# A third of a bit-search's counts moved from VectorE to ScalarE, the last attention batch finished in halves, and one expert's low weight parts taken in quarters

## The chip, the cores and the metric

The kernel runs on one core of one Trainium2 chip. The metric is the device time of one execution in microseconds (us); the figure for a kernel is the median of several executions. The traces come from one further execution, recorded by the hardware profiler. PE is TensorE (PEld its weight loads), DVE is VectorE, ACT is ScalarE, POOL is GpSimd and SP is SyncE, which only issues transfers here.

## The reference: what is computed

A block in two stages for 16 sequences (batches) of 112 tokens with 256 features. The first is a gated cross attention, the second a mixture of 8 experts in which every expert chooses its own tokens.

```python
# stage 1, per batch: 375 context rows and the 112 tokens are the keys, the tokens are the queries; 8 heads of 64
q = l2norm(latents @ Wq) * q_scale;  k = l2norm(kv_input @ Wk) * k_scale;  v = kv_input @ Wv
attn = softmax(where(mask, q @ k.T * 8, -max));  out = layer_norm(concat(attn @ v) @ Wo)
x = x + tanh(g_xattn) * out
# stage 2, over all 1792 tokens
S = sigmoid(layernorm(x) @ Wg).T                # 8 x 1792
G, I = top_k(S, 448)                            # each expert's 448 best tokens
hid = gelu(x2[I] @ W1 + b1);  out = (hid @ W2 + b2) * G[..., None]
x = x + tanh(g_ffn) * scatter_add(out at I)
```

## The kernel before, in words

**Products.** Most weights and activations are held as two parts, a high part (`ACT.Copy` into a float32r tile, on ACT) and a low part (the source less the high part, on DVE), and `products` issues three matmuls for each product. So every weight needs a `high` step on ACT and then a `low` step on DVE.

**Order.** Each engine has its own instruction list, written out by hand; semaphores tie the lists together and nothing reorders them. Attention is a pipeline over slots: at slot `s`, batch `s` has its scores and softmax done, batch `s-1` its last heads, context and output projection, and batch `s-2` its gate logits. Four last slots are written out in `finish(a, b, c, d)`, which are slots 14 to 17. Batch 15's last two heads are thus in slot `c` (`k = -1`), and its gate logits in slot `d`.

**The end of batch 15.** For a head, ACT scales the probabilities (`scale_p`), PE transposes them (`transpose_p`) into PSUM tile `bankP`, and ACT copies them out (`empty_p`, into `pT`). `attend` multiplies two pairs of heads with V into `bankO`; `high_o` (ACT) and `low_o` (DVE) split that context; `project_out` multiplies with Wo into `bankV`. Then DVE takes mean and variance (`out_stats`), POOL the inverse root, DVE adds the residual (`out_rows`), takes mean and variance again (`gate_stats`, tile `mv_g`), POOL takes that inverse root (`gate_rstd`), DVE normalises (`gate_norm`), PE transposes (`transpose_x2`), ACT copies (`empty_t`), PE forms 8 gate logits per token (`gate_logits`) and ACT copies them (`empty_logits`). In the same stretch ACT makes the high parts of the first expert's W1 and W2 (`first_high1`, `first_high2`, in halves), and DVE, behind `gate_norm(d)`, the low parts, each in one instruction of 128x2048 (`low_w2_first`, `low_w1_first`).

**The search.** DVE then copies all logits to `tied`, PE transposes them to `score` (128 rows: batch by expert, 112 columns), and the threshold of each expert is searched in 16 rounds, two bits a round. A round is a closed circle: three counts on DVE of how many values reach each of three candidates (`hit`, with the sums into `count`), one small matmul that adds the counts of all batches of an expert (`bankO`), a comparison with 448 (`reached`), and the next candidates (`cand`).

```python
for n in range(TRIES):                                    # TRIES = 3
    last = nc.vector.tensor_scalar(hit[:, n, :], values, cand[:, n:n + 1], None, ALU.is_ge, ALU.add,
                                   accum_out=count[:, n:n + 1])
```

After the search, ties are settled, places numbered, and a one-hot product (`hot`, `find`) gives the row numbers (`ids`), from which POOL gathers the first expert's 448 tokens in four indirect transfers (tile `ex`). PE runs 26 idle matmuls (`warm(26)`) in between. Then the experts follow, 8 in a chain.

**Weight transfers.** SP loads W1 and W2 of the next expert (1 MB each) into `raw1` and `raw2`, each as soon as the low part of the present one has been taken (`w1_low`, `w2_low`), W1 first.

## Time and profile before

| | |
|---|---|
| runs | 728.62, 731.31, 729.86 us |
| median | 729.86 us |
| the profiled execution | 727.47 us, of which the span of the engines is 725.70 us |
| PE busy | 664.2 us, 92% of the span |
| DVE busy | 569.3 us, 78% |
| ACT busy | 501.2 us, 69% |
| POOL busy | 349.9 us, 48% |
| PE's share of the chain that ended last | 85% |
| DVE's share of it | 7% |

The shares are means over stages that differ. Attention lasts from 0 to about 485 us of the span, the search and what follows it to about 537 us, the experts to the end. Times below are counted from the start of the span. A duration in the rows is an instruction's own; the next one on the same engine can start before it ends, so what an instruction costs its engine is the distance between two starts.

### The profile page before, as it was taken

What the parts mean: (1) busy time and instruction counts of PE and PEld (TensorE: products, weight loads), DVE (VectorE), ACT (ScalarE), POOL (GpSimd) and SP (SyncE); (2) the same over time, 40 slices, a digit from 0 to 9 for tenths busy, and PEclk for the clock granted to TensorE, in tenths of its full rate; (3) what the DMA queues carried; (4) which work ended last, traced back from release to release, by engine and by line L of the source; (5) the groups of instructions that cost most, each with busy time, mean ns of one, the idle gap of its engine ahead of it and who ended that gap; (6) DMA issues with size and microseconds to landing.
All of it is one profiled execution on the core that took longest, in us unless ns stands there. A gap on an engine that the chain in (4) does not pass through costs nothing.

```text
span 725.7 us, 15902 instructions
## 1 busy us (share of the span) xinstructions
PE 664.2 (92%) x4735; PEld 549.0 (76%) x4735; DVE 569.3 (78%) x1551; ACT 501.2 (69%) x1018; POOL 349.9 (48%) x382
## 2 busy tenths in 40 slices
PE   7899999999999999999999999941299999999993
PEld 7667877877777778778778777730289999999993
DVE  7888888888888888889888877458758887778770
ACT  2679888989989989889889899950015544455530
POOL 1644564654654645546546536131043466555633
PEclk9999999999999999999999999985579999999998
DMA  7310140110101100101100000013012465545522
GB/s 206 110 36 1 29 163 14 37 36 24 34 20 39 34 19 28 46 13 34 46 13 6 19 13 8 14 39 117 0 33 90 100 163 156 153 102 132 124 26 27
DMA packets 29894, 41.80 MB, mean 58 GB/s; under 512 B 3488, under 2 KB 23904, under 8 KB 29856
## 3 DMA queue, kind: packets, MB, share of 16 engines
q1 hardware_dynamic: 24224, 33.99, 15.1%
q0 software_dynamic: 5632, 7.34, 6.1%
q8 instruction: 19, 0.31, 0.2%
q14 instruction: 19, 0.16, 0.1%
HBM read 33.98 MB, written 7.34 MB: 57 GB/s over the span
## 4 chain that ended last, share of the span: by engine, by line
PE 85%; DVE 7%; issue 2%; ACT 1%; DMA 1%; POOL 1%; SPq 0%; POOLq 0%; DVEq 0%; ACTq 0%
PE bankK L410 21%; PE bankV L410 20%; PE bankS L410 11%; PE bankO L1932 7%; PE bankP L1916 7%; PE bankS L1906 7%; PE bankT L1882 4%; DVE hit L1619 2%; PE bankT L1837 2%; PE bankT L1891 1%; DMA lat_w<-in_L_xattn_ln_l_b_dram 1%; PE bankO L2175 1%; PE bankT L2194 1%; DVE cand L1627 1%; PE bankT L1964 1%
## 5 line engine op out<-in xcount | busy, mean ns | idle before, releaser
L525 POOL TENSOR_TENSOR rnorm<-ss_max,minus_half 122x8 f32<-122x8 f32 (+1 forms) x80 | 134.9, 1686 | 6.7
L410 PE MATMUL bankV<-even 128*122 128x512 f32 x384 | 105.3, 409 | 0.0
L410 PE MATMUL bankK<-even 128*122 128x512 f32 x366 | 99.8, 408 | 1.0 <-DVE even L1315 0.5
L1248 DVE CUSTOM_DVE_ANT_0 prob<-bankS,nm 112x488 f32<-112x488 f32 x128 | 82.3, 661 | 18.1 <-PE bankS L1906 15.6
L633 POOL DMA_INDIRECT ex<-tokens_scratch,idx x32 | 48.1, 1504 | 96.3 <-issue 73.0
L523 POOL TENSOR_SCALAR ss_max<-ss 122x8 f32<-122x8 f32 (+1 forms) x80 | 27.9, 349 | 133.2 <-DVE ss L1213 133.1
L772 ACT ACTIVATE prob<-prob,least 112x488 f32<-112x488 f32 x128 | 90.3, 708 | 1.0 <-DVE least L1248 0.8
L779 ACT ACTIVATE prob<-prob,rden 112x488 f32<-112x488 f32 x128 | 84.2, 706 | 0.0
L410 PEld LDWEIGHTS bankK<-even 128*122 128x122 f32 x366 | 63.8, 185 | 22.5 <-issue 6.2
L786 ACT ACTIVATE pT<-bankP 122x448 f32<-122x448 f32 x128 | 69.5, 543 | 15.4 <-PE bankP L1916 13.3
L1213 DVE TENSOR_REDUCE ss<-sq 122x8 f32<-122x512 f32 (+1 forms) x80 | 54.7, 684 | 30.7 <-ACT sq L735 29.6
L410 PEld LDWEIGHTS bankV<-even 128*122 128x122 f32 x384 | 66.4, 185 | 13.1
L1916 PE MATMUL bankP<-ident,prob 112*122 112x112 f32 x512 | 71.7, 262 | 1.7 <-ACT pT L786 1.6
L1119 ACT ACTIVATE hid<-bankS,bT 128x448 f32<-128x448 f32 x64 | 40.7, 636 | 41.0 <-PE bankS L410 34.0
L1916 PEld LDWEIGHTS bankP<-ident,prob 112*122 112x122 f32 x512 | 56.5, 140 | 16.1 <-issue 9.1
L652 POOL DMA_INDIRECT out_dram<-y,idx_y x32 | 48.9, 1529 | 32.3 <-DVE y L1744 15.5
L1906 PE MATMUL bankS<-kT,qT 64*112 64x488 f32 x384 | 58.9, 411 | 0.0
L735 ACT ACTIVATE sq<-bankK 122x512 f32<-122x512 f32 (+1 forms) x76 | 45.5, 599 | 18.0 <-PE bankK L410 17.7
L1932 PE MATMUL bankO<-pT,V 122*64 122x112 f32 x1024 | 56.1, 262 | 0.7 <-ACT pT L786 0.7
L1932 PEld LDWEIGHTS bankO<-pT,V 122*64 122x64 f32 x1024 | 49.3, 137 | 8.7 <-issue 5.5
L743 ACT ACTIVATE kraw<-bankK 122x512 f32<-122x512 f32 (+1 forms) x76 | 45.7, 602 | 0.0
L1231 DVE TENSOR_TENSOR kn<-kraw,rnorm 122x512 f32<-122x512 f32 x64 | 43.7, 683 | 1.5 <-POOL rnorm L525 1.5
(241 smaller groups left out, 1444.4 us busy)
## 6 DMA issues: line engine op xcount, KB each, us to landing
raw<-in_L_ffn_W_dram SPq DMA_DIRECT2D x16, 1024.0 KB, 5.8
ctx_in<-in_ctx_dram SPq DMA_DIRECT2D x16, 375.0 KB
x_in<-in_x_dram SPq DMA_DIRECT2D x16, 112.0 KB
x_res<-in_x_dram SPq DMA_DIRECT2D x16, 112.0 KB, 2.1
out_dram<-x SPq DMA_DIRECT2D x16, 112.0 KB, 1.9
tokens_scratch<-x SPq DMA_DIRECT2D x16, 112.0 KB, 1.9
raw<-in_L_xattn_Wkv_dram SPq DMA_DIRECT2D x2, 512.0 KB, 8.6
mask<-in_mask_BxS_bk_dram SPq DMA_DIRECT2D x1, 656.2 KB, 8.8
```

The costliest lines, as they stand in the source:

```text
L410: mm = nc.tensor.matmul(out, lhs(a), rhs(b), start=first and n == 0, stop=last and n == 2)
L525: nc.gpsimd.tensor_tensor(rnorm[0:rows, m, :], ss_max[0:rows, m, :], minus_half[0:rows, 0:H], ALU.pow).then_inc(rn_done, 1)
L633: nc.gpsimd.indirect_dma_start(ex[:, par, t, :], None, tokens[:, :], bass.IndirectOffsetOnAxis(ap=idx[:, par, t:t + 1], axis=0), bounds_ch ...
L652: nc.gpsimd.indirect_dma_start(out_rows[:, :], bass.IndirectOffsetOnAxis(ap=idx_y[:, par, t:t + 1], axis=0), y[:, par, t, :], None, bounds ...
L772: nc.scalar.activation(prob[:, h % 4, :], prob[:, h % 4, :], ACT.Exp, bias=least[:, h:h + 1], scale=-1.0, accum_out=den[:, par, h:h + 1]). ...
L779: nc.scalar.activation(prob[:, h % 4, :], prob[:, h % 4, :], ACT.Copy, scale=rden[:, h:h + 1]).then_inc(scaled, 1)
L786: nc.scalar.activation(pT[0:KR, h, :, :], bankP[0:KR, 0:KT * S].rearrange("p (t s) -> p t s", t=KT), ACT.Copy).then_inc(p_free, 1)
L1213: nc.vector.tensor_reduce(ss[0:rows, m, :], sq[0:rows, m % 2, :].rearrange("p (h d) -> p h d", h=H), AX.X, ALU.add).then_inc(ss_done, 1)
L1248: nc.vector.tensor_tensor_reduce(prob[:, h % 4, :], bankS[0:S, h % 2, 0:KP], nm[:, par, :], 1.0, MIN_START, ALU.add, ALU.min, least[:, h:h ...
L1906: last = nc.tensor.matmul(bankS[0:S, side, 0:KP], qT[rows, par, a, pair, :], kT[rows, par, k, pair, :], start=(n == 0), stop=(n == 2), til ...
L1916: last = nc.tensor.transpose(bankP[0:KR, t * S:(t + 1) * S], prob[:, h % 4, t * KR:(t + 1) * KR], ident[0:S, 0:S])
L1932: last = nc.tensor.matmul(bankO[rows, pair * S:(pair + 1) * S], V[0:KR, par, t, h * DH:(h + 1) * DH], pT[0:KR, h, t, :], start=(t == 0), s ...
```

## The change

**The search.** Two counts stay on DVE. The third is made by ACT: `Sign` of value plus a negated candidate, summed over the row. The third candidate is therefore kept with a minus sign (`step`, `drop` and the first `cand` likewise), and its sum of signs is compared with 2*448-1792 instead of 448, by way of a tile `needed`; the comparison becomes a `scalar_tensor_tensor`. ACT waits for the candidates (`cand_done`), and PE for the counts of both engines (`counted`, `signs_done`). ACT's 16 instructions stand behind its sigmoid.

**Batch 15.** Odd heads are transposed into `bankK`, even ones into `bankP`, so that a head waits for the copy of the head before the last one. The last two pairs of heads go to `bankS` with a hand-over each; the context is split in two halves, and the projection is made in two halves. ACT's copies of W1 stand behind the context's copies and no longer between them. On DVE, batch 13's gate steps move ahead of the last `divide`; POOL adds residual and bias early. For batch 15, the transpose takes the centred rows (`gate_center`, into `y_o`), and the inverse root is applied when the logits are copied (`last_logits`). PE gets 3, 8 and 2 idle matmuls (`warm`) around the last logits.

**Low parts.** W1's and W2's low parts are taken in four pieces of 128x512 each. W1's stand: one ahead of `out_stats(c)`, three ahead of `tied`. W2's stand: one behind `eqT`, three between `hot(0)` and `ids(0, 0, 0)`.

```diff
+        def p_bank(slot, k, h):
+            if not slot.steady and slot.s + k == B - 1 and h % 2:
+                return bankK
+            return bankP
...
@@ gpsimd, finish
                 residual(a)
+                residual_and_bias(b)
+                residual_and_bias(c)
+                gate_rstd(b)
                 output_rstd(b)
-                residual_and_bias(b)
-                gate_rstd(b)
                 gate_rstd(c)
-                residual_and_bias(c)
                 output_rstd(c)
                 gate_rstd(d)
...
@@ scalar
+            def high_o_last(slot, part):
+                b, _, _ = slot.at(-1)
+                wait_for(act, pv_done, H * b + 4 * part + 4)
+                wait_for(act, wo_full, b)
+                cols = slice(2 * part, 2 * part + 2)
+                bank = bankS[:, 0, :] if part else bankO
+                nc.scalar.activation(oT[:, 0, cols, :], pieces(KI, S)(bank)[:, cols, :], ACT.Copy).then_inc(o_high, 1)
...
+            def last_logits(slot):
...
+                nc.scalar.activation(logits[:, bass.ds(b * E, E)], bankT[bank][0:S, 0:E], ACT.Copy,
+                                     scale=rstd_g[:, par:par + 1]).then_inc(t_free[bank], 1)
...
                 empty_p(c, -1, 6)
+                empty_p(c, -1, 7)
+                high_o_last(c, 0)
+                empty_t(b, "x2T", x2T[:, :, :], pieces(KD, S))
+                high_o_last(c, 1)
                 first_high1(0)
-                empty_p(c, -1, 7)
-                high_o(c)
+                empty_logits(b)
                 first_high1(1)
-                empty_t(b, "x2T", x2T[:, :, :], pieces(KD, S))
-                empty_logits(b)
-                first_high2(0)
                 empty_t(c, "x2T", x2T[:, :, :], pieces(KD, S))
                 empty_logits(c)
+                first_high2(0)
+                empty_t(d, "x2T", x2T[:, :, :], pieces(KD, S))
+                last_logits(d)
                 first_high2(1)
-                empty_t(d, "x2T", x2T[:, :, :], pieces(KD, S))
-                empty_logits(d)
...
+            for i in range(BITS):
+                values = hi_f if i < BITS // 2 else lo_f
+                act.wait_ge(cand_done, round_no(i))
...
+                    nc.scalar.activation(sign[:, :], values[:, :], ACT.Sign, bias=cand[:, TRIES - 1:TRIES],
+                                         accum_out=count[:, TRIES - 1:TRIES]).then_inc(signs_done, 1)
...
@@ vector
+            def gate_center(slot):
...
+                nc.vector.tensor_scalar(y_o[:, :], x1[:, par, :], mv_g[:, par, 0:1], None, ALU.subtract).then_inc(xc_done, 1)
+
+            def low_w1_first(k):
+                wait_for(dve, w1_high, k // 2 + 1)
+                cols = slice(k % 2 * FF // 2, (k % 2 + 1) * FF // 2)
+                last = nc.vector.tensor_tensor(even1[:, 1, k // 2, cols], raw1[:, k * FF // 2:(k + 1) * FF // 2],
+                                               even1[:, 0, k // 2, cols].bitcast(F32), ALU.subtract)
...
+                gate_stats(b)
+                gate_norm(b)
                 divide(c, -1, 3)
                 out_stats(b)
                 out_rows(b)
-                gate_stats(b)
+                low_o_last(c, 0)
                 gate_stats(c)
-                low_o(c)
-                gate_norm(b)
+                low_o_last(c, 1)
                 gate_norm(c)
+                low_w1_first(0)
                 out_stats(c)
                 out_rows(c)
                 gate_stats(d)
+                gate_center(d)
                 gate_norm(d)
-                low_w2_first()
-                low_w1_first()
+                for k in range(1, 4):
+                    low_w1_first(k)
...
                 for i in rounds:
+                    dve.wait_ge(cand_done, round_no(i))
                     with nc.allow_low_precision(reason="counts up to 112 are exact"):
-                        for n in range(TRIES):
+                        for n in range(TRIES - 1):
                             last = nc.vector.tensor_scalar(hit[:, n, :], values, cand[:, n:n + 1], None, ALU.is_ge,
                                                            ALU.add, accum_out=count[:, n:n + 1])
...
-                    link(nc.vector.tensor_scalar(reached[:, :], bankO[:, 0:TRIES], float(CAP), None, ALU.is_ge, ALU.add,
-                                                 accum_out=passed[:, :]))
...
+                    link(nc.vector.scalar_tensor_tensor(out=reached[:, :], in0=bankO[:, 0:TRIES], scalar=0.0, in1=needed[:, :],
+                                                        op0=ALU.add, op1=ALU.is_ge, accum_out=passed[:, :]))
...
             nc.vector.tensor_copy(eqT[:, :], bankP[0:S, 0:P // 2].bitcast(BF16)).then_inc(eqT_copied, 1)
+            low_w2_first(0)
             dve.wait_ge(prefix_full, 1)
...
             hot(0)
+            for k in range(1, 4):
+                low_w2_first(k)
             ids(0, 0, 0)
...
@@ tensor
+            def attend_last(slot, pair):
+                b, par, _ = slot.at(-1)
+                wait_for(pe, neg_done, H * (b + 1))
+                wait_for(pe, p_free, H * b + 2 * pair + 2)
+                attend_pair(bankS[:, 0, :], par, pair).then_inc(pv_done, 2)
...
                 attend(b, 0, 0)
+                transpose_x2(b)
                 transpose_p(c, -1, 6)
                 transpose_p(c, -1, 7)
-                attend(c, -1, 1)
-                project_out(c)
-                transpose_x2(b)
+                attend_last(c, 2)
+                attend_last(c, 3)
+                project_last(c, 0)
                 gate_logits(b)
+                project_last(c, 1)
                 transpose_x2(c)
+                warm(3)
                 gate_logits(c)
-                transpose_x2(d)
+                warm(8)
+                transpose_centered(d)
+                warm(2)
                 gate_logits(d)
...
             for i in range(BITS):
                 pe.wait_ge(counted, i + 1)
+                pe.wait_ge(signs_done, i + 1)
```

The lists of the engines show three places. The first is on PE, from the last two heads of batch 15 to the output projection, `bankV<-wo,oT`. Before:

```order
L1916 MATMUL bankP<-ident,prob 122x112 [waits p_free,scaled]
L1916 MATMUL bankP<-ident,prob 122x112 x3
L1916 MATMUL bankP<-ident,prob 122x112 [waits p_free,scaled]
L1916 MATMUL bankP<-ident,prob 122x112 x3
L1932 MATMUL bankO<-pT,V 64x112 [waits p_free]
L1932 MATMUL bankO<-pT,V 64x112 x15
L410 MATMUL bankV<-wo,oT 112x256 [waits v_free,wo_free,o_low,wo_low]
L410 MATMUL bankV<-wo,oT 112x256 x11
L1956 MATMUL bankT0<-ident,x2 128x112 [waits t_free0,x2_done]
L1956 MATMUL bankT0<-ident,x2 128x112
```

Now, with the same starting point:

```order
L1994 MATMUL bankP<-ident,prob 122x112 [waits p_free,k_free,scaled]
L1994 MATMUL bankP<-ident,prob 122x112 x3
L1994 MATMUL bankK<-ident,prob 122x112 [waits p_free,k_free,scaled]
L1994 MATMUL bankK<-ident,prob 122x112 x3
L2002 MATMUL bankS<-pT,V 64x112 [waits p_free,neg_done]
L2002 MATMUL bankS<-pT,V 64x112 x7
L2002 MATMUL bankS<-pT,V 64x112 [waits p_free,neg_done]
L2002 MATMUL bankS<-pT,V 64x112 x7
L424 MATMUL bankV<-wo,oT 112x256 [waits wo_free,o_low]
L424 MATMUL bankV<-wo,oT 112x256 x5
L2073 MATMUL bankT1<-wg,x2T 112x8 [waits t_free1,t_free0,small_in]
L2073 MATMUL bankT1<-wg,x2T 112x8
L424 MATMUL bankV<-wo,oT 112x256 [waits o_low]
L424 MATMUL bankV<-wo,oT 112x256 x5
```

The context of the pairs now lands in `bankS` with a wait for each pair, and the projection's twelve matmuls are two groups of six with their own wait for `o_low`, with batch 13's logits in between; batch 13's transpose has moved ahead of the heads.

The second place is on DVE, from batch 15's second statistics (`stat_g`, `mv_g`) to `tied`. Before:

```order
L1294 BN_STATS stat_g<-x1 112x6 [waits x2_done,x1_done]
L1297 BN_AGGR mv_g<-stat_g 112x2 [waits g_stat]
L1308 TENSOR_SCALAR x2<-x1,mv_g,rstd_g 112x256 [waits t_full0,x2_out1,g_rstd]
L1352 TENSOR_TENSOR even2<-raw2,even2 128x2048 [waits w2_high]
L1346 TENSOR_TENSOR even1<-raw1,even1 128x2048 [waits w1_high]
L1597 TENSOR_SCALAR tied<-logits 112x128 [waits t_free1,t_free0]
```

Now:

```order
L1336 BN_STATS stat_g<-x1 112x6 [waits x2_done,x1_done]
L1339 BN_AGGR mv_g<-stat_g 112x2 [waits g_stat]
L1400 TENSOR_SCALAR y_o<-x1,mv_g 112x256 [waits g_mv]
L1350 TENSOR_SCALAR x2<-x1,mv_g,rstd_g 112x256 [waits t_full0,x2_out1,g_rstd]
L1406 TENSOR_TENSOR even1<-raw1,even1 128x512 [waits w1_high] x3
L1664 TENSOR_SCALAR tied<-logits 112x128 [waits t_free1,t_free0]
```

The 128x2048 piece of W2 is gone from here, that of W1 has shrunk to three quarters, and the centring stands ahead of the instruction that waits for `g_rstd`.

The third place is on DVE, from the one-hot rows of expert 0 (`onehot`) to its row numbers (`idx`). Before:

```order
L1684 TENSOR_TENSOR onehot<-slot_ids,row_no 112x896 x2
L1723 COPY idx_f<-bankO 112x4 [waits id_full]
L1725 SCALAR_TENSOR_TENSOR idx<-bankO,idx_f 112x4 [waits v_exp]
```

Now:

```order
L1755 TENSOR_TENSOR onehot<-slot_ids,row_no 112x896 x2
L1414 TENSOR_TENSOR even2<-raw2,even2 128x512 [waits w2_high] x3
L1794 COPY idx_f<-bankO 112x4 [waits id_full]
L1796 SCALAR_TENSOR_TENSOR idx<-bankO,idx_f 112x4 [waits v_exp]
```

Three quarters of W2's low part stand ahead of the instruction that waits for `id_full`.

## Rows read from the trace of the kernel before

**Rows 1.** Windows: busy us of each engine, PE's clock, transfers' share, GB/s.

```profile
480.00:500.00 20.00, 4.09 (x22) 2.85 (x22) 15.80 (x67) 4.98 (x10) 4.52 (x9) 0.57 0.39 131
```

**Rows 2.** PE in order of time: start, us, line, instruction, count, [idle before].

```profile
473.75 0.57 PE L1916 MATMUL bankP<-ident,prob 112*122 112x112 f32 x4 [0.72 <-ACT pT L786]
475.03 1.75 PE L1932 MATMUL bankO<-pT,V 122*64 122x112 f32 x32 [0.72 <-ACT pT L786]
478.14 1.64 PE L410 MATMUL bankV<-wo,oT 128*112 128x256 f32 x12 [1.35 <-issue]
```

**Rows 3.** ACT in order of time, the end of attention.

```profile
471.28 1.28 ACT L779 ACTIVATE prob<-prob,rden 112x488 f32<-112x488 f32 x2
...
473.50 1.05 ACT L800 ACTIVATE even<-raw 128x1024 fp32r<-128x1024 f32 x1
474.45 0.54 ACT L786 ACTIVATE pT<-bankP 122x448 f32<-122x448 f32 x1
476.83 0.54 ACT L795 ACTIVATE oT<-bankO 128x448 fp32r<-128x448 f32 x1 [1.85 <-PE bankO L1932]
...
486.76 0.18 ACT L720 ACTIVATE logits<-bankT 112x8 f32<-112x8 f32 x1 [1.02 <-PE bankT L1964]
```

**Rows 4.** DVE in order of time: an instruction of 512 columns; the end of attention.

```profile
447.11 0.68 DVE L1231 TENSOR_TENSOR kn<-kraw,rnorm 122x512 f32<-122x512 f32 x1
447.71 0.17 DVE L1256 RECIPROCAL rden<-den 112x2 f32<-112x2 f32 x1
...
479.81 0.43 DVE L1261 BATCH_NORM_STATS2 stat_o<-bankV 112x6 f32<-112x256 f32 x1 [1.13 <-PE bankV L410]
...
482.95 0.18 DVE L1297 BATCH_NORM_AGGREGATE mv_g<-stat_g 112x2 f32<-112x6 f32 x1 [0.16 <-DVE stat_g L1294]
484.24 0.41 DVE L1308 TENSOR_SCALAR x<-x,mv_g,rstd_g 112x256 f32<-112x256 f32 x1 [1.10 <-POOL rstd_g L562]
484.57 2.28 DVE L1352 TENSOR_TENSOR even<-raw,even 128x2048 fp32r<-128x2048 f32 x1
...
488.97 0.56 DVE L1597 TENSOR_SCALAR tied<-logits 112x128 f32<-112x128 f32 x1
```

**Rows 5.** DVE in order of time, one round of the search.

```profile
494.03 0.22 DVE L1627 SCALAR_TENSOR_TENSOR cand<-step,passed,ahead 128x3 f32<-128x3 f32 x1
494.28 0.33 DVE L1619 TENSOR_SCALAR_CACHE_REDUCE hit<-hi_f,cand 128x112 f32<-128x112 f32 x1
...
494.54 0.32 DVE L1619 TENSOR_SCALAR_CACHE_REDUCE hit<-hi_f,cand 128x112 f32<-128x112 f32 x1
...
495.40 0.16 DVE L1625 TENSOR_SCALAR_CACHE_REDUCE reached<-bankO 128x3 f32<-128x3 f32 x1 [0.21 <-PE bankO L2150]
...
495.61 0.22 DVE L1627 SCALAR_TENSOR_TENSOR cand<-step,passed,ahead 128x3 f32<-128x3 f32 x1
```

**Rows 6.** ACT in order of time: an instruction with an accumulator; the sigmoid.

```profile
460.18 0.69 ACT L772 ACTIVATE prob<-prob,least 112x488 f32<-112x488 f32 x1
460.78 0.19 ACT L772 ACTIVATION_READ_ACCUMULATOR prob<-prob,least 112x1 f32 x1
...
488.31 0.31 ACT L1080 ACTIVATE sig<-logits 112x128 f32<-112x128 f32 x1
```

**Rows 7.** DVE in order of time, after the search.

```profile
520.30 0.16 DVE L1646 COPY earlier<-bankO 128x1 f32<-128x1 f32 x1 [0.37 <-PE bankS L2158]
...
528.38 0.16 DVE L1723 COPY idx_f<-bankO 112x4 f32<-112x4 f32 x1 [1.01 <-PE bankO L2175]
```

**Rows 8.** PE in order of time, the idle matmuls before the experts.

```profile
528.18 8.87 PE L1820 MATMUL bankK<-ident 128*128 128x128 f32 x52
```

**Rows 9.** Chain that ended last: start, us, what; the last gather of expert 0.

```profile
534.35 2.73 DMA ex<-tokens_scratch,idx
```

**Rows 10.** The tile of the gathered tokens: time from issue to landing.

```profile
DMA to landing us min/median/max: 2.7/4.3/8.6
```

**Rows 11.** Page, transfers: the expert weights, KB each, us to landing.

```profile
raw<-in_L_ffn_W_dram SPq DMA_DIRECT2D x16, 1024.0 KB, 5.8
```

113 lines of the change are left out of this document (81 added, 32 removed).

## The prediction, made before the changed kernel had run

> **What bounds the kernel now.** I read the windows first, then the chain of waits, then each engine in order of time from 440 to 540 us. PE is the bound of attention and of the experts, but not of what lies between. From 480 to 500 us it is busy for 4.09 of 20 us at a granted clock of 0.57, while DVE is busy for 15.80 [rows 1]. Between about 470 and 537 us the program is one thread of hand-overs, and every change here is made in or beside it. So I cost it as a latency, link by link. Whatever shortens the thread should arrive at the end undiminished, since the experts' chain starts from it. The one thing outside the thread that can move is a weight transfer.
>
> **Batch 15, up to its projection.** ACT scales heads 6 and 7 from 471.28, in 1.28 us, so head 7 is scaled at 472.56 [rows 3]. What leads there (exponentials on a full ACT) is not changed. Before, PE waits 0.72 us for ACT's copy of head 6 and transposes head 7 only at 473.75; ACT's copy of it stands behind a 1.05 us copy of W1 and starts at 474.45; PE starts both pairs at 475.03 and ends them at 476.78 [rows 2, 3]. With two banks, head 7 is transposed from about 472.6 to 473.1, ACT copies it in 0.54 us to about 473.65, the pair of heads 4 and 5 is multiplied meanwhile, and only the last pair, half of 1.75 us, follows: 474.6. That is 2.2 us earlier. The hand-over from context to projection costs 1.35 us before (478.14 less its wait) [rows 2] for a whole tile on ACT (0.54) and one on DVE. For half tiles I take 1.0, an estimate; it can't be above 1.35, nor much below 0.7, since two starts and a wait each stay. Of the projection's 1.64 us [rows 2] only half follows: 0.82. The first half and batch 13's logits fill the gap. The projection ends near 476.5 instead of 479.8, so 3.3 us earlier.
>
> Not all of it counts, because DVE has `gate_norm(c)` and a quarter of W1 in front of `out_stats(c)`. Batch 14's `gate_stats` stands behind the first half's low part, so it ends near 475.0. From the end of `mv_g` (482.95 + 0.18 = 483.13) to `gate_norm` the trace has 1.1 us through POOL [rows 4], so `gate_norm(c)` starts near 476.05 and frees DVE at 476.4. An instruction of 512 columns costs DVE 0.60 us from start to start (447.11 to 447.71) [rows 4]. So `out_stats(c)` starts at 477.0 to 477.1 instead of 479.81: **-2.7 us**. Bounds: -1.7, if ACT's copy of W1, which that quarter waits for, comes a copy (1.05) late, and -3.3, if nothing is in the way. POOL's early bias removes a wait of batch 14 only, which has slack, and batch 13's gate steps on DVE fill the time before the last exponential has ended.
>
> **From `mv_g` to `tied`.** Before this takes 488.97 - 483.13 = 5.84 us: 1.1 for POOL, then `gate_norm`, then 4.4 us of low parts, the first of them at 484.57 [rows 4]. The logits themselves were copied at 486.76 + 0.18 = 486.94 [rows 3], 2.0 us before `tied`. Now DVE needs 1.1 for POOL (the centring hides in it), 0.33 for `gate_norm` (484.24 to 484.57) and three quarters, 1.80: 3.25 us. The other branch, centring, transpose, copy, logits, copy, took 486.94 - 484.65 = 2.3 us from the end of `gate_norm`, and starts 0.5 us after `mv_g`: 2.8 us. DVE is last: 5.84 - 3.25 = **-2.6 us**. The inverse root that now leaves the thread of the logits thus saves nothing beyond what DVE allows, and the idle matmuls cost nothing as long as they end before DVE does. Later in the program 26 of them, 52 records, take 8.87 us, 0.34 each with the clock partly low [rows 8]; eight are at most about 3 us behind `gate_logits(c)` at about 478, so done near 481 when the centred rows come. If they are late by 1 us, the branch has 3.8 against 3.25 and the gain is 2.0. Bounds: -1.6 to -3.
>
> **The search.** A round is 495.61 - 494.03 = 1.58 us, a closed circle [rows 5]. Counts start 0.26 us apart (494.28, 494.54), and one goes: 16 x 0.26 = **-4.1 us**, if ACT is not later than DVE's two. DVE's second count ends about 0.03 + 0.26 + 0.32 = 0.61 us after the candidates, its sum slightly later. ACT's count has no row. The nearest in width is the sigmoid, 128 columns in 0.31 without an operand as bias; with such a bias and 488 columns an exponential has 0.69, and its sum is read from 0.60 to 0.79 after its start [rows 6]. So the count and its sum take between 0.41 and 0.79; being of the sigmoid's width, I take 0.47, and 0.05 for the start, an estimate from DVE's own next count, which follows the candidates by 0.03 (494.25 to 494.28). 0.52 is below 0.61, and ACT is hidden. At the upper end, 0.84 would cost 0.2 us a round, and the search would give 1.3 instead of 4.1. The comparison with its second operand has 0.16 before [rows 5]; another form of the same width, the one that makes `cand`, has 0.22, so between 0 and 0.06 a round, 0 to 1.0 us; I take 0, as its scalar is no operand. The engines' lists keep one table load ahead of the sigmoid and none among the 16 counts. ACT's late copy of W2 (1.05) and the sigmoid end well before the first round.
>
> **W2's quarters.** The first stands where DVE waited 0.37 us for PE [rows 7]; 0.60 less that is **+0.2**. The other three, 1.80 us, stand in a wait of 1.01 us before `idx_f` [rows 7]: **+0.8**. Not nothing: the gathers start from `idx`. W2's low part itself is needed only in expert 0's second product. Bounds: 0.9 to 1.3 together.
> The page "VectorE: DVE Perf Modes" of the Trainium skill (The TRN2 errata) speaks against cutting: every instruction pays its fixed cost again, by its formula 691 ns for 512 columns of `tensor_tensor`. The row agrees on the duration (0.68), but the next instruction starts after 0.60. With 0.69 a piece, the seven pieces in the thread would cost 0.6 us more and the sum would be 0.6 less.
>
> **The gathers.** W2 of expert 1 is loaded when W2's low part is taken, so before it lay ahead of the search and now it starts about 1 us before POOL's gathers. It takes 5.8 us [rows 11]. The last gather is issued at 534.35 and lands in 2.73 us [rows 9]; over all experts gathers take 2.7 to 8.6 us, median 4.3 [rows 10]. As the load would be done when the last gather is issued, some 6 us later, I take **+0.2**; bounds 0 and +4.5 (the fourth being then as slow as a bad one, part of it before its turn). PE's 26 idle matmuls start from `find(0)` as before, so PE would wait about 1 us more behind them.
>
> **Sum.** -2.7 - 2.6 - 4.1 + 0.2 + 0.8 + 0.2 = -8.2 us. The profiled execution took 727.47 us, so the changed one would take 719.3. That execution is 2.4 us under the median of the runs, 729.86; I put the change on the median: **721.7 us**.
>
> **Rivals.**
> *ACT sets the round.* For it: the exponential's 0.79, and that ACT waits anew for each round. Against it: four times the columns in that row. The search gives 1.3, and with the dearer comparison 0.3; the sum is -5.4 to -4.4: 724.4 to 725.5 us.
> *The gathers meet the W2 load.* For it: the median landing of 4.3. Against it: the last gather comes late. At the median, +1.6: 723.1; at the bound, 726.0 us. The page "DMA: Bandwidth & Descriptors" of the Trainium skill (Issuing engines are not separate DMA queues) says that transfers of SP and POOL interleave on the same 16 engines; the spread of the landings agrees with it.
> *The tail gives half.* DVE still stands between, the copies of W1 on ACT come late, or the idle matmuls hold PE at the low clock. -2.7 instead of -5.3: 724.3 us.
> *Slower: a table for each count.* If `Sign` had ACT load a table each time, a load lies between 486.94 and 488.31 in the rows, 1.37 us [rows 3, 6]; ACT's path is 0.05 + 1.37 + 0.47 = 1.89 against some 0.68, a round has 2.53 us, and the search costs 15.2 us more than before instead of giving 4.1: +11.1, 741 us. It decides against the change from 0.5 us a round above the forecast (8.2/16). Against it: the list has no such load.
>
> **How the numbers follow.** A measurement here tells about 0.5%, 3.6 us, from no change. Forecast within 1.5 us: 0.63. ACT sets the round: 0.10. Gathers delayed by 1.5 us or more: 0.10. Half of the tail: 0.11. A table for each count, or a round as long for another reason: 0.03. More gained than forecast by 1.5 us: 0.03. The range, 718.0 to 725.8, takes in the rivals of the same sign and leaves out the slow one and what is at the far ends. Faster by over 0.5% is all but two of them piled up, and the slow one: 0.90; within 0.5%, two rivals together: 0.06; slower 0.04.
>
> **What would show it.** Rounds of 1.32 us; PE's small matmul waiting for DVE, not ACT, and if it is ACT, the second case holds. `out_stats(c)` at 477.1 and `tied` at 483.7, with DVE's quarters directly ahead of it. `idx_f` without a wait, 0.8 us later than the search alone would put it. The last gather's landing near 2.7 to 3.0 us. Attention up to 470 us and the experts' stage should be of the same length; if either has moved by over 1 us, I have missed something.

## The result, and the profile after

The changed kernel took 720.62, 721.35, 719.94 and 718.29 us, a median of 720.28; the kernel before, run beside it, 729.51 (728.62 to 731.31). The ratio is 0.9878 with a 95% interval of 0.9858 to 0.9899: faster by 1.2%. The forecast was 721.7, with a range of 718.0 to 725.8. The profiled execution took 720.62 us with a span of 718.8. So the profiles differ by 6.9 us of span and the medians by 9.2: the execution profiled before was 2.0 us under its median, that of after 0.3 above. What follows splits the 6.9; executions of one kernel differ by up to 2 us in attention alone (`out_stats(c)` starts anywhere from 475.40 to 477.47 in three profiles of the changed kernel), so only differences inside the thread count.

This table is my own, made from start times in the two traces. A link is named by the step that ends it.

| link | before | after | difference | forecast |
|---|---|---|---|---|
| start of `out_stats(c)` | 479.81 | 477.47 | -2.34 | -2.7 |
| end of `mv_g` to `tied` | 5.84 | 3.38 | -2.46 | -2.6 |
| `tied` to the first count | 3.73 | 2.68 | -1.05 | 0 |
| first count to `eqT` | 27.00 | 23.36 | -3.64 | -4.1 |
| `eqT` to `idx_f` | 8.68 | 9.53 | +0.85 | +1.0 |
| `idx_f` to the tokens on PE | 8.74 | 9.11 | +0.37 | +0.2 |
| the rest, to the end of the span | 188.6 | 190.0 | +1.4 | 0 |

(`out_stats(c)` to `mv_g` is 0.04 longer.) The page and the stretch of [rows 1], after; columns as there:

```profile
PE 667.1 (93%) x4761; PEld 552.5 (77%) x4761; DVE 565.3 (79%) x1529; ACT 508.7 (71%) x1051; POOL 349.7 (49%) x382
...
480.00:500.00 20.00, 3.87 (x24) 2.42 (x22) 15.68 (x96) 7.62 (x24) 3.81 (x7) 0.59 0.22 71
```

**The tail of batch 15.** PE in order of time, to be read against [rows 2]:

```profile
472.32 0.60 PE L1994 MATMUL bankP<-ident,prob 112*122 112x112 f32 x4
472.91 0.60 PE L1994 MATMUL bankK<-ident,prob 112*122 112x112 f32 x4
473.44 1.78 PE L2002 MATMUL bankS<-pT,V 122*64 122x112 f32 x32
...
476.28 0.95 PE L424 MATMUL bankV<-wo,oT 128*112 128x256 f32 x6
...
478.32 2.03 PE L1893 MATMUL bankK<-ident 128*128 128x128 f32 x16
481.37 0.41 PE L2057 MATMUL bankT<-ident,y_o 112*128 112x112 f32 x2 [1.02 <-DVE y_o L1400]
```

The second transpose (472.91) has no wait behind the first any more, since it has a bank of its own. The projection's second half starts at 476.28 and ends at about 477.2, where [rows 2] has 479.8 for the whole. The idle matmuls (478.32) end 1.02 us before the centred rows come at 481.37: they are in nobody's way. DVE, against [rows 4]:

```profile
477.47 0.42 DVE L1303 BATCH_NORM_STATS2 stat_o<-bankV 112x6 f32<-112x256 f32 x1
...
480.61 0.18 DVE L1339 BATCH_NORM_AGGREGATE mv_g<-stat_g 112x2 f32<-112x6 f32 x1 [0.16 <-DVE stat_g L1336]
480.95 0.37 DVE L1400 TENSOR_SCALAR y_o<-x,mv_g 112x256 f32<-112x256 f32 x1 [0.16 <-DVE mv_g L1339]
482.04 0.41 DVE L1350 TENSOR_SCALAR x<-x,mv_g,rstd_g 112x256 f32<-112x256 f32 x1 [0.72 <-POOL rstd_g L576]
482.37 1.89 DVE L1406 TENSOR_TENSOR even<-raw,even 128x512 fp32r<-128x512 f32 x3
484.17 0.22 DVE L1664 TENSOR_SCALAR tied<-logits 112x128 f32<-112x128 f32 x1
```

`out_stats(c)` follows a quarter of W1 by 0.60 (476.87 to 477.47). The centring, 0.37 at 480.95, lies in POOL's 1.1 us; three quarters start at 482.37, and `tied` at once behind them. The logits were copied by ACT at 482.92 to 483.19, a microsecond earlier, so DVE is last, as forecast.

**The search**, against [rows 5]. ACT first, then DVE, one undisturbed round, then PE's totals in it:

```profile
484.15 1.28 ACT L1110 ACT_TABLE_LOAD   x1
...
489.87 0.39 ACT L1116 ACTIVATE sign<-hi_f,cand 128x112 f32<-128x112 f32 x1 [0.85 <-DVE cand L1696]
490.16 0.19 ACT L1116 ACTIVATION_READ_ACCUMULATOR sign<-hi_f,cand 128x1 bf16 x1
```

```profile
489.61 0.22 DVE L1696 SCALAR_TENSOR_TENSOR cand<-step,passed,ahead 128x3 f32<-128x3 f32 x1
...
490.12 0.33 DVE L1688 TENSOR_SCALAR_CACHE_REDUCE hit<-hi_f,cand 128x112 f32<-128x112 f32 x1
...
490.74 0.16 DVE L1694 SCALAR_TENSOR_TENSOR reached<-bankO,needed 128x3 f32<-128x3 f32 x1 [0.21 <-PE bankO L2265]
...
490.95 0.22 DVE L1696 SCALAR_TENSOR_TENSOR cand<-step,passed,ahead 128x3 f32<-128x3 f32 x1
```

```profile
490.52 0.19 PE L2265 MATMUL bankO<-count,same_e 128*128 128x3 bf16 x1 [1.15 <-DVE hit L1688]
```

A round lasts from 489.61 to 490.95, 1.34 instead of 1.58 us. From the end of `cand` (489.83) ACT's sum takes until 490.35, 0.52 us, and DVE's second count until 490.45, 0.62: ACT is hidden, by 0.1 us, and PE waits for DVE. The only table load (484.15) stands ahead of the sigmoid. The comparison (490.74) takes 0.16 as before.

**DVE beside POOL.** What I had not forecast stands ahead of the search. DVE and POOL of the changed kernel:

```profile
485.24 0.22 DVE L1669 TENSOR_SCALAR fold<-score 128x112 int32<-128x112 int32 x1
485.49 0.28 DVE L1670 TENSOR_TENSOR key<-score,fold 128x112 int32<-128x112 int32 x1
...
486.18 0.44 DVE L1673 TENSOR_SCALAR hi_f<-half_i 128x112 f32<-128x112 int32 x1
...
487.36 0.35 DVE L1692 TENSOR_TENSOR ahead<-cand,drop 128x3 f32<-128x3 f32 x1
...
487.93 0.57 DVE L1696 SCALAR_TENSOR_TENSOR cand<-step,passed,ahead 128x3 f32<-128x3 f32 x1
```

```profile
485.92 0.62 POOL L687 CAST carry<-sig 112x128 bf16<-112x128 f32 x1 [3.92 <-ACT sig L1110]
...
487.90 0.59 POOL L683 TENSOR_TENSOR rest<-rest,carry 112x128 f32<-112x128 f32 x1
```

And both in the kernel before:

```profile
490.84 0.69 DVE L1603 TENSOR_TENSOR key<-score,fold 128x112 int32<-128x112 int32 x1
```

```profile
490.82 0.59 POOL L669 TENSOR_TENSOR rest<-rest,carry 112x128 f32<-112x128 f32 x1
```

`fold` and `key` take 0.22 and 0.28, while POOL does nothing. Once POOL's carry steps start at 485.92, `hi_f` takes 0.44, `ahead` 0.35 instead of 0.16 and `cand` 0.57 instead of 0.22. In the trace of before the carry steps lay from 488.78 to 492.0, over `tied` (0.56, [rows 4]), `fold` (0.42), `key` (0.69) and `half_i` (0.52). The change made DVE's thread earlier than the sigmoid's, so most score steps got out of POOL's way (-1.05) and the first round into it (+0.35). How much of it does is not fixed: in the three profiles of the changed kernel `tied` to the first count takes 2.68, 2.60 and 3.33 us and the stretch to `eqT` 23.36, 23.35 and 23.10. In the third, POOL's steps fall on `half_i` (0.59) and `hi_f` (0.63), and the first round is stretched to 1.42 only. Together the two links take 26.04, 25.95 and 26.43 us.

**Behind the search**, against [rows 7]:

```profile
510.35 0.68 DVE L1414 TENSOR_TENSOR even<-raw,even 128x512 fp32r<-128x512 f32 x1
510.95 0.15 DVE L1717 COPY earlier<-bankO 128x1 f32<-128x1 f32 x1
...
517.93 1.89 DVE L1414 TENSOR_TENSOR even<-raw,even 128x512 fp32r<-128x512 f32 x3
519.74 0.15 DVE L1794 COPY idx_f<-bankO 112x4 f32<-112x4 f32 x1
```

The first quarter of W2 costs its 0.60, and a wait of 0.37 before `earlier` is gone; the three others (517.93) push `idx_f` to 519.74, without a wait. PE from there, against [rows 8]; the chain's last gather, against [rows 9]; and the clock by windows of 2 us:

```profile
518.84 8.71 PE L1893 MATMUL bankK<-ident 128*128 128x128 f32 x52
528.85 0.61 PE L2300 MATMUL bankP<-ident,ex 112*128 112x112 f32 x4 [1.30 <-DMA ex<-tokens_scratch,idx]
...
531.44 11.44 PE L424 MATMUL bankS<-exT,even 128*128 128x448 f32 x48 [0.81 <-DVE exT L1775]
```

```profile
525.71 3.10 DMA ex<-tokens_scratch,idx
```

```profile
528.00:530.00 2.00, 1.15 (x15) 1.15 (x16) 0.00 (x0) 0.44 (x2) 0.00 (x0) 1.00 0.01 4
530.00:532.00 2.00, 1.19 (x15) 1.09 (x14) 1.76 (x7) 1.82 (x3) 0.00 (x0) 0.81 0.00 0
532.00:534.00 2.00, 2.00 (x7) 1.80 (x6) 1.93 (x4) 0.00 (x0) 1.16 (x2) 0.50 0.00 0
```

The idle matmuls last from 518.84 to 527.55. The last gather takes 3.10 us of the chain up to its landing, where [rows 9] has 2.73; over all experts gathers take 2.7 to 8.8 us from issue to landing, median 4.3, as before [rows 10]. PE waits 1.30 us for the gathered tokens, where it did not wait before, and 0.81 for their high parts. In the windows the granted clock is 1.00 (2.4 GHz), then 0.81, then 0.50 (1.2 GHz) from 532 to 534, although PE is busy again. The first expert's 48 matmuls on `bankS` take 11.27 us up to the next transposes instead of 10.20. The first 24 of them in the kernel before:

```profile
539.70 5.09 PE L410 MATMUL bankS<-exT,even 128*128 128x448 f32 x24 [0.80 <-DVE exT L1704]
```

### The profile page after: what moved, and what is told of

It reads as the page before. It is cut to its first block, busy times and chain, and to the rows that moved or that the text cites. A ratio compares the mean times of both kernels' runs of the same rounds, so it can differ in the third digit from the quotient of the medians.

```text
span 718.8 us, 15986 instructions
## 1 busy us (share of the span) xinstructions
PE 667.1 (93%) x4761; PEld 552.5 (77%) x4761; DVE 565.3 (79%) x1529; ACT 508.7 (71%) x1051; POOL 349.7 (49%) x382
## 4 chain that ended last, share of the span: by engine, by line
PE 87%; DVE 6%; issue 2%; POOL 1%; DMA 1%; ACT 1%; SPq 0%; POOLq 0%; DVEq 0%; ACTq 0%
PE bankK L424 21%; PE bankV L424 20%; PE bankS L424 12%; PE bankO L2002 7%; PE bankS L1979 7%; PE bankP L1994 7%; PE bankT L1955 4%; PE bankT L1910 2%; DVE hit L1688 1%; PE bankT L1964 1%; DMA lat_w<-in_L_xattn_ln_l_b_dram 1%; PE bankT L2309 1%; PE bankO L2290 1%; DVE cand L1696 1%; PE bankT L2073 1%
## 5 line engine op out<-in xcount | busy, mean ns | idle before, releaser
L800 ACT ACTIVATE pT<-bankP 122x448 f32<-122x448 f32 x124 | 67.2, 542 | 15.0 <-PE bankP L1994 14.5
L1994 PE MATMUL bankP<-ident,prob 112*122 112x112 f32 x496 | 69.4, 262 | 0.2 <-ACT pT L800 0.2
L1994 PEld LDWEIGHTS bankP<-ident,prob 112*122 112x122 f32 x496 | 54.9, 140 | 13.7 <-issue 6.8
L2002 PE MATMUL bankO<-pT,V 122*64 122x112 f32 x992 | 54.4, 262 | 0.0
L2002 PEld LDWEIGHTS bankO<-pT,V 122*64 122x64 f32 x992 | 47.7, 137 | 7.7 <-issue 5.5
```

Of the source, the lines that this page charges most:

```text
L800: nc.scalar.activation(pT[0:KR, h, :, :], p_bank(slot, k, h)[0:KR, 0:KT * S].rearrange("p (t s) -> p t s", t=KT), ACT.Copy).then_inc(p_fre ...
L1994: last = nc.tensor.transpose(bank[0:KR, t * S:(t + 1) * S], prob[:, h % 4, t * KR:(t + 1) * KR], ident[0:S, 0:S])
L2002: last = nc.tensor.matmul(bank[rows, pair * S:(pair + 1) * S], V[0:KR, par, t, h * DH:(h + 1) * DH], pT[0:KR, h, t, :], start=(t == 0), st ...
```

## The experiments

All ratios are to the kernel before, run on the same chip: medians 728.61 (nine runs) for the first four, 729.83 (seven) for the next four, 728.61 (eleven) for the last four. "Changed" is the changed kernel.

**The changed kernel again**, to have it on the same chip as the next three.

> The changed kernel once more, as the base for the other kernels on the same chip. It should repeat its ratio of 0.988 to the kernel before (0.986 to 0.990). In the first trace PE stood idle for 1.30 us behind its 26 idle matmuls, and its clock was at 0.50 from about 531.6 to 534.5 us. If that drop is a rule of this order of work, it shows again; if it came by chance, the first 48 matmuls of expert 0 take 10.3 us here as before the change and not 11.4.

Measured: 721.46 us (718.89 to 721.55), ratio 0.9885 [0.9855, 0.9914]. PE's wait for the tokens was 1.51 us, and the 48 matmuls took 12.59: the low clock came again, for longer.

**W2's four quarters behind the gathers' steps.**

```diff
-            low_w2_first(0)
...
             hot(0)
-            for k in range(1, 4):
-                low_w2_first(k)
             ids(0, 0, 0)
...
             hot(1)
+            for k in range(4):
+                low_w2_first(k)
             lows_ex(0)
```

> All four quarters of W2's low part stand between the one-hot rows of expert 1 and the low parts of the gathered tokens, where DVE is idle for 4.6 us. My theory, that these quarters sit in the thread and that W2's load meets the gathers: 0.6 us comes back behind eqT, 0.8 before the row numbers, 0.4 at the last gather's landing (back to 2.7 us), and 1.1 from PE's clock, since PE would no longer be idle behind its idle matmuls: 2.5 to 3.0 us less than the changed kernel. The rival, that a cover exists and W2's placing is free: within 0.5 us of the changed kernel.

Measured: 725.61 us (724.36 to 726.95), ratio 0.9952 [0.9937, 0.9968]. `idx_f` came 0.85 us earlier as expected, and the kernel is slower by some 4 us. My expectation missed what the quarters fall on. DVE and POOL of this kernel:

```profile
525.48 2.49 DVE L1414 TENSOR_TENSOR even<-raw,even 128x512 fp32r<-128x512 f32 x4
```
```profile
525.74 3.10 POOL L647 DMA_INDIRECT ex<-tokens_scratch,idx  x1 [0.30 <-issue]
```

POOL's fourth gather, whose instruction takes 1.00 us in the changed kernel (525.71), takes 3.10 here. DVE's four quarters stand beside it, from 525.48 to 527.97. PE waits 6.30 us for the tokens, and from the fourth gather's start to PE it takes 8.52 us instead of 3.14. Of the 5.4 more, 2.1 is the instruction. The other 3.3 lie behind its end at 528.84; SP issued W2's next load, 1 MB, at 528.00, and the transfer engines are full (a share of 1.00 or more) from 530 to 533, just ahead of PE's start at 534.26. That load is the likely cause, but no run separates it.

The price of such a neighbour stood in the trace of before, among the later experts:

```profile
581.91 3.47 POOL L633 DMA_INDIRECT ex<-tokens_scratch,idx  x1 [0.30 <-issue]
```

```profile
582.18 2.28 DVE L1697 TENSOR_TENSOR even<-raw,even 128x2048 fp32r<-128x2048 f32 x1
```

Five of its gathers (at 581.91, 604.05, 626.12, 648.25 and 670.20) take 3.36 to 3.51 us, each with a low part of 128x2048 starting within 0.31 us of it; their next ones take 1.00.

**Five more idle matmuls** ahead of the experts.

```diff
-            warm(26)
+            warm(31)
```

> 31 instead of 26 idle matmuls before expert 0; nothing else. They last 1.1 us longer at the high clock, so they end just before the last gather lands. Theory, that PE's idle time of 1.3 us lets its clock fall and that this costs 1.1 us at half speed in expert 0's first product: idle near 0.2 us, clock 1.00 after 528 us, and 1.1 us less in all. Rival, that the clock fell for another reason: the same time as the changed kernel, or up to 0.3 us more.

Measured: 719.49 us (717.49 to 720.92), ratio 0.9869 [0.9838, 0.9901]; the interval overlaps the changed kernel's, so the gain of 2.0 in the medians isn't settled by the times. The trace is plain:

```profile
528.32 0.61 PE L2300 MATMUL bankP<-ident,ex 112*128 112x112 f32 x4 [0.26 <-DMA ex<-tokens_scratch,idx]
...
530.91 5.10 PE L424 MATMUL bankS<-exT,even 128*128 128x448 f32 x24 [0.81 <-DVE exT L1775]
```

The wait is 0.26 us, and the first 24 matmuls take 5.10, as before the change; the 48 take 10.21 up to the next transposes. The span is 717.2 against 719.7 in the profile of the changed kernel beside it. The 48 matmuls alone differ by 2.4 (10.21 against 12.59); the other differences, of up to 0.7 us each, nearly cancel.

**The third count back on DVE**, the rest of the change kept.

```diff
-                    nc.scalar.activation(sign[:, :], values[:, :], ACT.Sign, bias=cand[:, TRIES - 1:TRIES],
-                                         accum_out=count[:, TRIES - 1:TRIES]).then_inc(signs_done, 1)
...
-                        for n in range(TRIES - 1):
+                        for n in range(TRIES):
...
-                pe.wait_ge(signs_done, i + 1)
```

> The third count is made by DVE again, with the comparison's new form kept; everything else as changed. Theory, that ACT's count is wholly hidden and each round lost one count: rounds of 1.58 us instead of 1.33, so 16 x 0.25 = 4.0 us more than the changed kernel, less about 0.3 to 0.4 if DVE's slow first round (1.68 us with ACT's help) has nothing to do with ACT. Rival, that part of the gain came from the comparison or the hand-over: rounds of 1.50 us or less, and 2.7 us or less to lose.

Measured: 724.38 us (724.17 to 724.54), ratio 0.9937 [0.9914, 0.9960]. From the first count to `eqT` it takes 27.14 us, in rounds of 1.58, which is 3.8 more than in the changed kernel, as expected; the other links are the changed kernel's. The median is only 2.9 above that of the changed kernel beside it, whose 48 matmuls took 1.3 us longer in its profile than here (12.59 and 11.25).

**One quarter of W2 behind the first gates, three behind the landing.**

```diff
-            low_w2_first(0)
...
             hot(0)
-            for k in range(1, 4):
-                low_w2_first(k)
...
             gates(0, 0)
+            low_w2_first(0)
...
             hot(1)
+            dve.wait_ge(ex_in[0], 64)
+            for k in range(1, 4):
+                low_w2_first(k)
```

> One quarter of W2's low part stands right behind the first gates, the other three behind a wait for the landing of all four gathers of expert 0; so no subtraction of DVE runs while POOL makes the gathers' descriptors, and W2's load starts after the gathers. Theory from the last runs (DVE's subtractions held POOL's fourth gather, 3.10 us instead of 1.00, and the load then went ahead of its packets): 0.6 us comes back behind eqT, 0.8 before the row numbers, 0.3 at the last landing, 1.1 or more from PE's clock, less 0.1 because DVE is late for the gathered tokens: 2.7 us or more less than the changed kernel. Rival, that what hurt was only that the quarters stand behind the row numbers: slower than the changed kernel, as the last one was (by 4 to 5 us).

Measured: 721.29 us (720.43 to 721.86), ratio 0.9894 [0.9863, 0.9925]: no gain over the changed kernel. `eqT` to `idx_f` took 8.66 (-0.87, as expected). But the landing came no earlier: 3.49 us from the last gather to the tokens on PE, against 3.14, though W2's load was issued only at 531.19. The quarters stood in the way of the tokens' low parts (the first product 0.5 us later), and PE's wait of 0.91 and then 1.31 us were again followed by the low clock, 11.24 us for the 48. The fourth gather's instruction:

```profile
525.80 1.00 POOL L647 DMA_INDIRECT ex<-tokens_scratch,idx  x1 [0.30 <-issue]
```

1.00 us, with no quarter beside it, as this gather has in every other run. So the 3.10 goes with DVE's work beside it. And the load that SP issues in the changed kernel at 519.85, ahead of the gathers, is not seen to delay the last landing: in this one profile without it the landing was no earlier.

**Without the centring** (one execution): batch 15's gate is made as the other batches' are, through `gate_norm` and its transpose.

```diff
-                gate_center(d)
-                transpose_centered(d)
+                transpose_x2(d)
```

> Batch 15's rows are normalised before the transpose again, as for all other batches; everything else as changed. Theory, that DVE's three quarters of W1 set the start of the ties' step and the logits had about 1.0 us of slack: the logits come 1.1 us later, so the step from the second statistics' end to it grows from 3.4 us to 3.5 or 3.6. Rival, that the centring is worth the 1.1 us that POOL's inverse root takes: 4.4 us.

Measured: 721.33 us, once. `mv_g` to `tied` is 3.32 against 3.38, although the logits are copied later, at 484.52. Batch 15's logits are there at 484.70 and `tied` starts at 484.80, so hardly any slack is left. The centring is worth nothing as long as three quarters of W1 stand ahead of `tied`.

**The sigmoid before the late copy of W2** (one execution), so that POOL's carry steps fall on DVE's score steps again.

```diff
                 first_high2(0)
+                first_high2(1)
                 empty_t(d, "x2T", x2T[:, :, :], pieces(KD, S))
                 last_logits(d)
-                first_high2(1)
```

> ACT's last copy of W2 stands ahead of the last logits, so that the sigmoid, and POOL's five steps on it, start about 1 us earlier and lie beside DVE's steps on the scores, as before the change. Theory, that POOL's work slows DVE's short steps: from the ties' step to the first count about 3.5 us as before the change, instead of 2.7, and a first round of 1.33 instead of 1.68. Rival, that DVE's steps there were slow for a reason of their own place: 2.7 us as in the changed kernel.

Measured: 722.09 us, once. POOL's carry steps lie from 484.91 to 488.0, and DVE beside them:

```profile
484.99 0.52 DVE L1669 TENSOR_SCALAR fold<-score 128x112 int32<-128x112 int32 x1
485.55 0.69 DVE L1670 TENSOR_TENSOR key<-score,fold 128x112 int32<-128x112 int32 x1
```

0.52 and 0.69 instead of 0.22 and 0.28. `tied` to the first count takes 3.71, as before the change and more than in any profile of the changed kernel (2.60 to 3.33), and the first round is undisturbed.

**POOL's carry steps behind the second totals** (one execution).

```diff
+                    pool.wait_ge(totalled, 2)
```

> POOL waits for the second round of the search before its five steps on the sigmoids. Theory as for the kernel with the early sigmoid: from the ties' step to the first count 2.3 to 2.5 us instead of 2.7, first and second round 1.33 us each, and the rounds beside POOL's 3.2 us lengthened by 0.35 us in all or more; about even in sum. Rival: no step of DVE changes.

Measured: 720.38 us, once. `tied` to the first count takes 2.40 instead of 2.68, and `hi_f` is short again:

```profile
486.20 0.22 DVE L1674 TENSOR_SCALAR hi_f<-half_i 128x112 f32<-128x112 int32 x1
...
489.13 0.35 DVE L1697 SCALAR_TENSOR_TENSOR cand<-step,passed,ahead 128x3 f32<-128x3 f32 x1
```

The first round is undisturbed; now the second is stretched (0.35 for `cand` at 489.13, a round of 1.46), less than the first was. To `eqT` it takes 23.14 instead of 23.36: 0.5 in all, where the expectation had about nothing, and 0.4 to 0.9 against the three profiles of the changed kernel.

**The third count alone**, on the kernel before.

```diff
+                    nc.scalar.activation(sign[:, :], values[:, :], ACT.Sign, bias=cand[:, TRIES - 1:TRIES],
+                                         accum_out=count[:, TRIES - 1:TRIES]).then_inc(signs_done, 1)
...
-                        for n in range(TRIES):
+                        for n in range(TRIES - 1):
...
+                pe.wait_ge(signs_done, i + 1)
```

> The kernel before with the search's third count on ScalarE and nothing else. By the sum of terms read so far: rounds of 1.33 us instead of 1.58, so the stretch from the first count to the counts' transpose falls from 27.0 to 23.0 to 23.1 us, with the first round not slowed, since the last batch's sigmoid steps stand where they stood before, beside VectorE's steps on the scores; the steps from the first score step to the first count stay at 3.7 us; the last batch's own stretch and the experts' stage are unchanged. Span 4.0 less, ratio 0.9945. Rival: the rounds' gain is given back later, by PE waiting longer for the gathers behind its idle matmuls and its clock falling, since the gathers come 4 us earlier for the same count of idle matmuls: then the first expert's first 48 matmuls take over 11 us instead of 10.2, and the span falls by 3 or less, ratio 0.996.

Measured: 724.55 us (722.12 to 726.49), ratio 0.9939 [0.9919, 0.9959]: 4.06 less in the medians. First count to `eqT` 23.01, `tied` to the first count 3.72. The rival fell, and with it something I had believed of the clock:

```profile
534.20 0.60 PE L2208 MATMUL bankP<-ident,ex 112*128 112x112 f32 x4 [1.27 <-DMA ex<-tokens_scratch,idx]
...
536.77 5.09 PE L417 MATMUL bankS<-exT,even 128*128 128x448 f32 x24 [0.80 <-DVE exT L1726]
```

PE waits 1.27 us for the tokens, as long as in the changed kernel, and the 24 matmuls behind it take 5.09, the 48 10.22. The clock stayed. The wait has another origin here: from `idx_f` to the tokens it takes 8.73 us, as before the change (8.74), but the 26 idle matmuls take 7.64 us instead of 8.87, because the granted clock rose to 2.4 GHz 3.3 us after their start and not 5.9.

**W2's quarters ahead of `tied`.**

```diff
                 for k in range(1, 4):
                     low_w1_first(k)
+                for k in range(4):
+                    low_w2_first(k)
...
-            low_w2_first(0)
...
-            for k in range(1, 4):
-                low_w2_first(k)
```

> The changed kernel with all four low quarters of W2 ahead of the step on the tied scores, so that none stands behind the search. By the terms read so far: 2.5 us more from the last aggregate of mv_g to the tied scores (the quarters' 2.4 to 2.7), 0.85 less between the counts' transpose and the index, so about 1.5 to 1.8 longer up to the first gather. If that were all, the time would be 722 and more, ratio 0.990 to 0.991. The low clock of the first expert's matmuls costs the changed kernel 1.1 to 2.4; since the idle matmuls count from the same place, the wait behind them stays at 1.0 to 1.5 less the 0.85 that the index is earlier, and if it falls under 0.5 the clock stays and the kernel comes out even with the changed one, ratio 0.988. Rival: the quarters hide in the wait for ScalarE's and GpSimd's steps of the last gate, and the kernel is faster than the changed one.

Measured: 721.67 us (719.59 to 722.53), ratio 0.9892 [0.9867, 0.9917]. `mv_g` to `tied` 5.79 (+2.41), `eqT` to `idx_f` 8.67 (-0.86). The clock did not stay: a wait of 0.87 and 11.36 us for the 48. By the medians it is 1.3 us slower than the changed kernel beside it; the intervals overlap, so the links show the price of the place and the times don't settle it.

**Four edits together:** 30 idle matmuls; POOL's carry steps behind the second totals; one quarter of W2 behind `hot(0)`, one behind the first gates, two behind the landing.

```diff
+                    pool.wait_ge(totalled, 2)
...
-            low_w2_first(0)
...
             hot(0)
-            for k in range(1, 4):
-                low_w2_first(k)
+            low_w2_first(0)
             ids(0, 0, 0)
             gates(0, 0)
+            low_w2_first(1)
...
+            dve.wait_ge(ex_in[0], 64)
+            for k in range(2, 4):
+                low_w2_first(k)
...
-            warm(26)
+            warm(30)
```

> The changed kernel with four edits: 30 idle matmuls instead of 26 ahead of the experts; GpSimd's steps that carry the masks start only behind the second totals of the search; one low quarter of W2 where PE holds VectorE up in the last batch, one behind the last batch's gates as before, and two behind the landing of the gathers. By the terms read so far: 0.85 less between the counts' transpose and the index, 0.5 less from the tied scores to that transpose, PE's wait behind the idle matmuls under 0.3 us, so that the clock stays and the first 48 matmuls take 10.2 us instead of 11.3: 2.4 to 3.5 less than the changed kernel, about 717 us, ratio 0.983 to 0.985. Rival: the two quarters behind the landing delay the low parts of the gathered tokens, as one other run showed (the first product 0.5 us later), and the sum is 0.5 to 1 less than that.

Measured: 718.43 us (715.99 to 719.24), ratio 0.9861 [0.9838, 0.9883], the lowest of all. `eqT` to `idx_f` 8.68, `tied` to `eqT` 25.67 instead of 26.43, a wait of 0.65, the 48 matmuls in 10.20:

```profile
525.26 0.60 PE L2303 MATMUL bankP<-ident,ex 112*128 112x112 f32 x4 [0.65 <-DMA ex<-tokens_scratch,idx]
...
527.85 5.09 PE L424 MATMUL bankS<-exT,even 128*128 128x448 f32 x24 [0.81 <-DVE exT L1775]
```

Its span is 2.9 us below that of the changed kernel beside it (714.1 and 717.0), which started the tail at the same time (475.47 and 475.40). The medians are 2.0 apart, and three of its four runs lie below the changed kernel's lowest; the intervals still touch.

(What the expectation calls the last batch's gates are the first expert's: the first of these quarters stands ahead of `ids(0, 0, 0)`, the second behind `gates(0, 0)`.)

**The changed kernel beside the last three.**

> The changed kernel as it is, beside the other three on the same chip, to compare them with: 720 to 721.5 us, ratio 0.988. If its first 48 matmuls again take over 11 us behind a wait of 1.3 us or more, the low clock there is a standing price of the changed kernel; if they take 10.2 us in this profile, it is paid in some executions only.

Measured: 720.38 us (718.81 to 721.49), ratio 0.9886 [0.9867, 0.9906]; a wait of 1.17 us, 11.22 us for the 48.

In three profiles of three the changed kernel pays for the clock: 11.27, 12.59 and 11.22 instead of 10.20. The wait alone doesn't announce it: the expectation named 1.3 us or more, and it came behind 1.17. Of the kernel before there is one profile.

## Why the prediction came out, and where it missed

**The tail.** Forecast -2.7; it is -2.34 in an execution in which ACT scales heads 6 and 7 from 471.57 instead of 471.28 [rows 3], so -2.6 from there. The links are those of the forecast: the quarter of W1, not PE, stands directly ahead of `out_stats(c)`.

**`mv_g` to `tied`.** Forecast 3.25 us, measured 3.38. DVE ends last. That the centred logits are worth nothing beyond it was said and is shown by the one execution without them.

**The search.** Forecast -4.1, measured -3.64: 16 x 0.25, less 0.35 for the first round (486.85 to 488.53, 1.68 us). The rounds are 1.33 to 1.34, where 1.32 was named. Alone on the kernel before, with the first round undisturbed, 27.00 became 23.01. The count and its sum on ACT are there 0.52 after `cand`, as put. The comparison with a second operand costs nothing. The sum of the parts holds too: the third count alone gave 4.06 us, the rest of the change alone 728.61 - 724.38 = 4.23, together 8.3, and the changed kernel beside them was 7.2 and 8.2 below the kernel before.

**W2's quarters.** Forecast +1.0, measured +0.85, confirmed by four runs in which the quarters stood elsewhere (8.66 to 8.68 instead of 9.53).
The Trainium skill, page "VectorE: DVE Perf Modes" (The TRN2 errata), gives 0.69 us for such a piece; the trace agrees with that as a duration (0.68 at 510.35), but three pieces in a row took 1.80 from the first start to the next step (482.37 to 484.17), 0.60 each. The prediction counted seven pieces in the thread; there are eight (one and three of W1, one and three of W2), so by that figure the sum would have been 0.7 us less and not 0.6.

**The gathers.** Forecast +0.2, measured +0.37. Other profiles of the same kernel have 2.79 to 3.14 us from the last gather to PE, and a kernel with the load out of the way 3.49, so this term is within the spread, and nothing in it points to the load.

**Missed: POOL beside DVE's short steps, -1.05 + 0.35 in this profile, -0.3 to -0.8 in the three.** I took each DVE step outside the change at its old duration. `key`, 0.69 us for 112 columns, was in the trace of before, next to a count of as many columns in 0.33, and should have raised the question who stretches it. The two executions in which POOL's or ACT's steps were moved show it: the stretch goes wherever POOL's carry steps go. The three profiles of the changed kernel agree.
The Trainium skill, page "SBUF — State Buffer" (SBUF: two separate sides), says that VectorE and GpSimd share one pair of ports as an exclusive lock, taken by a VectorE instruction in a mode that uses both ports, or by one with two SBUF inputs against a GpSimd instruction that reads SBUF, and that the other engine blocks for the whole instruction. `key`, with two SBUF inputs, agrees: 0.28 alone, 0.69 beside POOL; the counts, with one, keep their 0.33 beside it (486.85, POOL busy from 486.62 to 487.21). The gather's 3.10 us beside four quarters of two inputs each agrees too. Not every case does: the third gather has `onehot` beside it, two inputs of 112x896 in bfloat16, and takes 1.21 us (524.19). What sets `onehot` apart, no run here shows.

**Missed: the clock behind the idle matmuls, +1.1.** The prediction said that PE would wait about 1 us more behind them, and gave that no price; it also said that the experts' stage moving by over 1 us would mean that something was missed. It moved by 1.4, of which 1.07 are the 48 matmuls. The step that failed is "PE's 26 idle matmuls start from `find(0)` as before, so PE would wait about 1 us more behind them", taken as free. With five more of them the wait fell to 0.26 us, the clock stayed and the 48 matmuls took 10.21. But the length of the wait doesn't decide alone:

| kernel | wait for the tokens | the 48 matmuls |
|---|---|---|
| before | none | 10.20 |
| five more idle matmuls | 0.26 | 10.21 |
| four together | 0.65 | 10.20 |
| third count alone | 1.27 | 10.22 |
| quarters ahead of `tied` | 0.87 | 11.36 |
| quarters behind the landing | 0.91 (then 1.31) | 11.24 |
| quarters behind the gathers' steps | 6.30 | 11.69 |
| third count back | 1.12 | 11.25 |
| POOL's steps late; sigmoid early; no centring | 1.26; 1.59; 2.21 | 11.26; 12.35; 11.53 |
| changed, three profiles | 1.30, 1.51, 1.17 | 11.27, 12.59, 11.22 |

A wait of 0.87 was followed by the low clock in one kernel, one of 1.27 was not in another. One difference is in the traces: before its 1.27 us wait, PE of the kernel with the third count alone had been at 2.4 GHz for 4.3 us, and that of the changed kernel for 3.1 to 3.5. But with the sigmoid early the clock fell behind 3.9 us at 2.4 GHz and a wait of 1.59. What decides stays open; no run was made for it.

Nor is the wait set by the change alone. The same 26 idle matmuls take 7.43 to 8.87 us in these profiles, by when the clock rises among them, and the kernel before has the longest, 8.87, in its only profile. Of the 1.30 us in the changed kernel, 0.7 is `idx_f` coming later against their start (0.20 us behind it before, 0.90 now), 0.4 the later landing and 0.2 their shorter time. So part of the +1.1 may be the execution; that five more of them kept the clock in one profile is what the runs show.

**The rivals.** ACT doesn't set the round and loads no table in it; the last gather didn't meet the load in the changed kernel, which moves from about 521 to 525.2, before it; the tail gave 4.8 us, more than half. The rival of the gathers may be right for another kernel, that with W2's quarters behind the gathers' steps.

**The sum.** The missed gain, -1.05, and the missed losses, +0.35 and +1.1 to +1.4, largely cancel. The forecast came out for its mechanisms in five links and by luck, that cancellation, in the others. It was a difference between two profiles, -8.2, and lies between the 6.9 by which the profiles differ and the 9.2 by which the medians do; those two are apart by the spread of one kernel's executions. That the time came within 1.4 us of 721.7 is therefore partly luck as well.
